# First conv1 pair in fp32 on raw inputs, small loads on a second queue, and the last group's closing layer worked by pairs

### What is the reference?

```python
# x [128,128,256], adj [128,128,128]; node count 128, width 256, all float32
h   = relu(bn1(conv1d_1tap(x.T)))                 # conv1: a 256x256 product, bn1 folded in
x_conv = relu(bn2(conv1d_17taps(h)) + x.T).T
s   = x @ w_se.T + b_se                           # 3 columns
A   = exp(-pairwise_dist(s)) * adj
x_nmp = A @ relu(x @ w_msg.T + b_msg)
# GRU cell on [x_conv, x_nmp] with state x
r, z = sigmoid(gates); n = tanh(gi_n + r * gh_n)
x = layernorm(x + (1 - z) * n + z * x)            # layer 0
x = layernorm(x + adj @ (x @ weight) + bias)      # layer 1
```

### What was edited?

- Start: conv1 of the first pair (q = 0) uses the loaded x and the scaled weights as fp32, without their splits; the splits of the weights are then needed from pair 1 on. The loads of bn1, the identity and the SE weights and bias move from SyncE's queue to ScalarE's. The raw weights lie where the high part of x of pair 0 would be. The rows of bn1's scale come ahead of those of its shift. High parts of the taps of pair 2 are taken before VectorE's last low parts of group 1.
- Middle steps: VectorE writes the normalised node rows (x2) before x's low part and u's low part.
- End: the four results of group 2 move from VectorE to ScalarE, two during the last gate and two near the end, with one more store. ScalarE's table load for the square root, and the low and high parts, statistics and scaled supports of the last group are put in the order of pairs (graphs 0 and 1, then 2 and 3).

```diff
+    x_at = upper.free[0][0]
     xp = [[sb(f"x_{part}_{i}", [P, KT, 2 * P], F32R) for part in ("high", "low")] for i in range(2)]
+    w_raw = over("conv1_raw", x_at, [P, KT, W_OUT], F32)
...
         def load_x(q):
-            if q >= 2:
-                sp.wait_ge(s_xl, q - 1)
+            if q == 2:
+                sp.wait_ge(s_c, 2)
+            elif q > 2:
+                sp.wait_ge(s_xl, q - 2)
...
         sp.dma_start(tdft[:], tap_dft).then_inc(s_tdft, 16)
         sp.dma_start(taps_in[0][:, 0:OFIRST], taps[:, 0:OFIRST]).then_inc(s_taps_first, 16)
-        sp.dma_start(bn[:, 0:4], bn1).then_inc(s_bn_in, 16)
-        sp.dma_start(ident[:], identity).then_inc(s_ident, 16)
         sp.dma_start(w_raw[:, :, 0:D], conv1_wT).then_inc(s_w_in, 16)
-        sp.wait_ge(s_pool, 5)
-        sp.dma_start(w_raw[:, :, D:D + SE], w_seT.rearrange("(k p) m -> p k m", p=P)[:, :, 0:SE]).then_inc(s_w_in, 16)
-        for row in (0, 32):
-            sp.dma_start(se_raw[row:row + 1, 0:SE], se_bias[0:SE].rearrange("s o -> o s")).then_inc(s_se_in, 16)
         sp.dma_start(taps_in[0][:, OFIRST:], taps[:, OFIRST:OSTEP]).then_inc(s_taps[0][0], 16)
         load_x(0)
...
-        for q in range(PAIRS):
-
-            pool.wait_ge(s_xh, q + 1)
+        for q in range(1, PAIRS):
+
+            pool.wait_ge(s_xh, q)
             pool.tensor_tensor(xp[q % 2][1][:], x[q % 2][:], xp[q % 2][0][:].bitcast(F32), ALU.subtract).then_inc(s_xl, 1)
...
         def x_high(q):
             act.wait_ge(s_x[q % 2], 16 * (q // 2 + 1))
-            if q >= 2:
+            if q == 2:
+                act.wait_ge(s_w, CONV1_SPLIT)
+            elif q > 2:
                 act.wait_ge(s_c, 2 * (q - 1))
...
-        taps_high(groups(0)[:OFIRST])
-        x_high(0)
-        taps_high(groups(0)[OFIRST:])
+        act.dma_start(bn[:, 0:4], bn1).then_inc(s_bn_in, 16)
+        act.dma_start(ident[:], identity).then_inc(s_ident, 16)
+        act.wait_ge(s_pool, 5)
+        act.dma_start(w_raw[:, :, D:D + SE], w_seT.rearrange("(k p) m -> p k m", p=P)[:, :, 0:SE]).then_inc(s_w_in, 16)
+        for row in (0, 32):
+            act.dma_start(se_raw[row:row + 1, 0:SE], se_bias[0:SE].rearrange("s o -> o s")).then_inc(s_se_in, 16)
+        taps_high(groups(0))
+        h_high(0)
         x_high(1)
-        h_high(0)
+        taps_high(groups(1)[:OFIRST + 1])
+        x_high(2)
+        taps_high(groups(1)[OFIRST + 1:])
         for q in range(PAIRS):
-            if q + 2 < PAIRS:
+            if 0 < q < PAIRS - 2:
                 x_high(q + 2)
             if q + 1 < PAIRS:
                 turns = tap_turns(q + 1)
-                if q == 0:
-                    taps_high(groups(1))
                 for b in range(2):
...
         dve.wait_ge(s_ident, 16)
-        dve.wait_ge(s_bn, 5)
         for n in range(2):
+            dve.wait_ge(s_bn, 3 + 2 * n)
             for k in range(KT):
                 at = n * D + k * P
                 dve.tensor_scalar(diag[:, at:at + P], ident[:], bn[:, n, k:k + 1], None, ALU.mult).then_inc(s_diag, 1)
-        taps_low(groups(0)[:OFIRST])
+        taps_low(groups(0)[:1])
+
+        dve.wait_ge(s_w_in, 32)
         dve.wait_ge(s_bc, 1)
-
-        dve.tensor_copy(bias[:, 0:D], b_bank[:, D:2 * D]).then_inc(s_w, 1)
+        for k in range(KT):
+            dve.tensor_tensor(w_raw[:, k, 0:D], w_raw[:, k, 0:D], scale_rows, ALU.mult).then_inc(s_w, 1)
+        taps_low(groups(0)[1:OFIRST])
+
+        dve.wait_ge(s_bc, 2)
         dve.wait_ge(s_se_in, 32)
+        dve.tensor_copy(bias[:, 0:D], shift_rows).then_inc(s_w, 1)
         dve.tensor_copy(bias[:, D:W_OUT], se_raw[:]).then_inc(s_w, 1)
-        dve.wait_ge(s_w, 5)
-        dve.tensor_tensor(bias[32:64, 0:D], b_bank[32:64, D:2 * D], bias[32:64, 0:D].bitcast(F32), ALU.subtract).then_inc(s_w, 1)
+        dve.wait_ge(s_w, SCALED + 2)
+        dve.tensor_tensor(bias[32:64, 0:D], shift_rows[32:64, :], bias[32:64, 0:D].bitcast(F32), ALU.subtract).then_inc(s_w, 1)
         dve.tensor_tensor(bias[32:64, D:W_OUT], se_raw[32:64, :], bias[32:64, D:W_OUT].bitcast(F32), ALU.subtract).then_inc(s_w, 1)
-        dve.wait_ge(s_w_in, 32)
-        for k in range(KT):
...
+        taps_low(groups(0)[OFIRST:])
+        chain = rounded_parts(dve, (s_w, SHIFT_ROWS), w[0][:], w[1][:], w_raw[:])
         assert chain[1] == CONV1_SPLIT
...
-        taps_low(groups(0)[OFIRST:])
         h_low(0)
-        taps_low(groups(1))
+        taps_low(groups(1)[:-1])
+        taps_in_high(2, 0)
+        taps_low(groups(1)[-1:])
+        taps_in_high(2, 1)
         h_low(1)
-        for n in range(len(OCHUNKS)):
-            taps_in_high(2, n)
...
         def conv1(q, batches=range(2)):
             i = q % 2
-            pe.wait_ge(s_xl, q + 1)
+            if q == 0:
+                pe.wait_ge(s_x[0], 16)
+                pe.wait_ge(s_w, SCALED)
+            else:
+                pe.wait_ge(s_xl, q)
+                pe.wait_ge(s_w, CONV1_SPLIT)
+            terms = [(xp[i][0], w[0]), (xp[i][0], w[1]), (xp[i][1], w[0])] if q else [(x[0], w_raw)]
             for b in batches:
                 wait(pe, s_hl, 2 * q + b - 2)
                 to = c_banks[(2 * q + b) % 3][:, 0:W_OUT]
-                n = 0
-                for l, r in ((0, 0), (0, 1), (1, 0)):
+                for n, (l, r) in enumerate(terms):
                     for k in range(KT):
-                        nc.tensor.matmul(to, xp[i][l][:, k, b * P:(b + 1) * P], w[r][:, k, :], start=n == 0, stop=False)
-                        n += 1
+                        nc.tensor.matmul(to, l[:, k, b * P:(b + 1) * P], r[:, k, :], start=n == k == 0, stop=False)
+                if q == 0:
+                    pe.wait_ge(s_w, SHIFT_ROWS)
                 nc.tensor.matmul(to, ones[:], bias[:], start=False, stop=True).then_inc(s_c, 1)
...
-        pe.wait_ge(s_diag, 2 * KT)
-        for n in range(2 * KT):
-            mm = nc.tensor.matmul(b_bank[:, n * P:(n + 1) * P], all_ones[:], diag[:, n * P:(n + 1) * P], start=True, stop=True)
-        mm.then_inc(s_bc, 1)
+        for n, to in enumerate((scale_rows, shift_rows)):
+            pe.wait_ge(s_diag, KT * (n + 1))
+            nc.tensor.matmul(to, all_ones[:], diag[:, n * D:(n + 1) * D], start=True, stop=True).then_inc(s_bc, 1)
         pe.wait_ge(s_taps[0][0], 16)
         taps_of(0, groups(0)[OFIRST:])
-        pe.wait_ge(s_w, CONV1_SPLIT)
         conv1(0)
...
-                    for batches in (range(GB),) if behind else (range(0, 2), range(2, 3)):
+                    for batches in (range(GB),) if now else (range(0, 2), range(2, GB)) if behind else (range(0, 2), range(2, 3)):
...
-                        if (m, k, part) == (GROUPS - 1, KT - 1, 0):
-                            act.activation(unread[:], eps[:, 0:1], ACT.Sqrt)
...
+                def results_beside(m, batches):
+
+                    act.wait_ge(S["yshift_beside"], 1)
+                    act.wait_ge(s_out, 16 * m)
+                    for b in batches:
+                        act.activation(res[:, b, :], y[:, b, :], ACT.Identity, bias=shift[:, 2, b:b + 1],
+                                       scale=rstd[:, 1, b:b + 1]).then_inc(S["res"], 1)
...
                 if behind and not now:
-                    u_high(g - 1, 1)
-                    for batches in result_parts(g - 1):
-                        deviations(0, "moments", "var", batches)
-                    support_high()
+                    u_high(g - 1, 1, 1)
+                    deviations(0, "moments", "var", range(0, 2))
+                    support_high(range(0, 2))
+                    deviations(0, "moments", "var", range(2, GB))
                     last_rows()
+                    support_high(range(2, GB))
+                    results_beside(g - 2, range(2, GB))
...
+                if ahead:
                     z_tanh(1)
+                elif now:
+                    z_tanh(1, 0)
+                    results_beside(g - 1, range(0, 2))
+                    u_high(g, 1, 0)
+                    z_tanh(1, 1)
+                    act.activation(unread[:], eps[:, 0:1], ACT.Sqrt)
...
-                if behind:
-
-                    for part, batches in enumerate(result_parts(g - 1)):
-                        dve.wait_ge(S["pe_uT"], g + part)
-                        norm_stats(0, lambda b: row_banks(now)[b // 2][:, (b % 2) * D:(b % 2 + 1) * D], "stats", "moments", g - 1, batches)
+                def node_moments(batches=range(GB)):
+                    dve.wait_ge(S["pe_uT"], g + (0 if now else batches.start // 2))
+                    norm_stats(0, lambda b: row_banks(now)[b // 2][:, (b % 2) * D:(b % 2 + 1) * D], "stats", "moments", g - 1, batches)
+
+                if behind and now:
+                    node_moments()
                 if now:
                     reset_and_sum(0)
-                if ahead and g >= 1:
-                    x_low(g + 1)
                 if behind:
...
-                        u_low(g - 1, 1)
                         dve.wait_ge(S["rstd"], g)
```

(68 more changed lines are left out.)

### What does the profiler show before the change?

The page is one execution under the profiler, slowest core; times in us unless marked ns, Lnnn a source line. Parts: engine busy times, 40 slices in busy tenths (PEclk is TensorE's granted clock), DMA queues, the critical chain, the costliest instruction groups (busy, mean ns, idle before and its releaser), DMA issues.

```text
span 274.6 us, 4249 instructions; the slowest of 8 cores (271.3 to 274.6 us)
## 1 busy us (share of the span) xinstructions
PE 261.2 (95%) x1520; PEld 228.7 (83%) x1520; DVE 198.8 (72%) x440; ACT 148.2 (54%) x266; POOL 86.7 (32%) x95
## 2 busy tenths in 40 slices
PE   7778999999999999999999999999999999999972
PEld 7677999998888888887888888888888888888971
DVE  0785777765356856955875878786979959998884
ACT  1445878776437843636756444647243753333363
POOL 1344677711476626010000026100083100390420
PEclk9999999999999999999999999999999999999999
DMA  6885355101877634266310041120400300003202
GB/s 126 225 177 132 75 162 158 51 0 29 250 250 230 192 104 159 85 179 167 103 55 0 0 153 50 31 75 2 134 19 2 115 0 0 4 1 115 79 0 76
DMA packets 18697, 25.84 MB, mean 94 GB/s; under 512 B 2036, under 2 KB 11892, under 8 KB 18676
## 3 DMA queue, kind: packets, MB, share of 16 engines
q1 hardware_dynamic: 18532, 25.44, 32.4%
q10 hardware_dynamic: 144, 0.13, 0.1%
HBM read 19.27 MB, written 6.29 MB: 93 GB/s over the span
## 4 chain that ended last, share of the span: by engine, by line
PE 72%; DVE 9%; DMA 8%; ACT 4%; issue 2%; SPq 2%; POOL 1%; DVEq 0%; ACTq 0%; POOLq 0%
PE gl_gate L1557 25%; PE gl_work L1557 14%; PE gl_gate L1579 10%; PE gl_work L482 5%; DMA tr_x<-xT 4%; PE gl_work L496 4%; PE gl_work L1579 3%; PE gl_gate L482 2%; DMA gl_spectra_in<-products_f 2%; PE gl_gate L463 2%; DMA x<-xT 2%; PE gl_work L1653 1%; PE gl_work L463 1%; DMA products_f<-yf_out 1%; PE gl_work L1666 1%
## 5 line engine op out<-in xcount | busy, mean ns | idle before, releaser
L922 POOL TENSOR_TENSOR gl_rstd<-gl_moments,gl_eps 128x4 f32<-128x4 f32 x3 | 1.7, 557 | 81.9 <-DVE gl_moments L1410 81.9
L753 POOL TENSOR_TENSOR hf_low<-spectra,hf_high 128x512 fp32r<-128x512 f32 x14 | 19.3, 1384 | 21.7 <-ACT hf_high L943 21.6
L323 POOL TENSOR_TENSOR tr_taps_low<-tr_taps,tr_taps_high 128x512 fp32r<-128x512 f32 (+1 forms) x11 | 17.1, 1558 | 13.8 <-DVE tr_taps_high L423 13.8
L379 DVE TENSOR_TENSOR taps_spectrum_low<-gl_work,taps_spectrum_high 128x448 fp32r<-128x448 f32 x24 | 14.9, 622 | 6.1 <-ACT taps_spectrum_high L343 6.0
L943 ACT ACTIVATE hf_high<-spectra 128x512 fp32r<-128x512 f32 x14 | 8.8, 631 | 17.5 <-PE gl_gate L1579 17.4
L1557 PE MATMUL gl_gate<-x_high,w_hh_high 128*128 128x512 f32 (+1 forms) x46 | 17.9, 389 | 0.0
L1557 PE MATMUL gl_gate<-gl_nmp_high,w_ih_high 128*128 128x512 f32 (+1 forms) x46 | 17.8, 386 | 0.0
L1557 PE MATMUL gl_gate<-x_low,w_hh_high 128*128 128x512 f32 (+1 forms) x46 | 17.6, 382 | 0.0
L1557 PE MATMUL gl_gate<-x_high,w_hh_low 128*128 128x512 f32 (+1 forms) x46 | 17.5, 381 | 0.0
L1557 PE MATMUL gl_gate<-gl_nmp_high,w_ih_low 128*128 128x512 f32 (+1 forms) x46 | 17.5, 380 | 0.0
L1557 PE MATMUL gl_gate<-gl_nmp_low,w_ih_high 128*128 128x512 f32 (+1 forms) x46 | 17.5, 380 | 0.0
(11 more groups left out here) (338 smaller groups left out, 890.4 us busy)
## 6 DMA issues: line engine op xcount, KB each, us to landing
products_f<-yf_out SPq DMA_DIRECT2D x16, 256.0 KB, 2.4
gl_spectra_in<-products_f SPq DMA_DIRECT2D x6, 512.0 KB, 4.0
tr_taps<-taps SPq DMA_DIRECT2D x7, 384.0 KB, 4.7
tr_taps<-taps SPq DMA_DIRECT2D x8, 256.0 KB, 3.7
tr_x<-xT SPq DMA_DIRECT2D x8, 256.0 KB, 4.4
x<-xT SPq DMA_DIRECT2D x4, 512.0 KB, 4.7
w_ih_raw<-w_ihT SPq DMA_DIRECT2D x4, 384.0 KB, 3.4
out<-gl_res SPq DMA_DIRECT2D x3, 512.0 KB, 3.0
```

What stands on the lines that cost most here:

```text
L323: pool.tensor_tensor(taps_low_in[q % 2][:, cut], taps_in[q % 2][:, cut], taps_high_in[:, cut].bitcast(F32), ALU.subtract).then_inc(s_il, 1)
L379: dve.tensor_tensor(weights_of(1, g), transformed(g), weights_of(0, g).bitcast(F32), ALU.subtract).then_inc(s_tl, 1)
L753: engine.tensor_tensor(hf[f % 2][1], spectra[:, :, 2 * f:2 * f + 2, :], hf[f % 2][0].bitcast(F32), ALU.subtract).then_inc(done, 1)
```

### How long did it take before?

| | |
|---|---|
| time, median of three | 276.41 us |
| profiled execution: its own time, its span | 276.36 us, 274.6 us |
| spans of the eight cores | 271.3 to 274.6 us |
| TensorE busy | 261.2 us, 95% |
| VectorE, ScalarE, GpSimd busy | 198.8, 148.2, 86.7 us |
| granted TensorE clock, eight cores | 0.993 to 1.0 |
| chain that ended last | TensorE 72%, VectorE 9%, DMA 8%, ScalarE 4% |

### Faster or slower?

New time over old: 0.9873, so faster.

The kernel after takes 273.1 us (median of four runs, 272.55 to 273.34), beside 276.38 us for the kernel before. The ratio is 0.9873, with a 95% interval of 0.9851 to 0.9895, so about 3.4 us are gone. The profiled execution took 272.94 us with a span of 271.1 us. TensorE was busy for 260.8 us, as before (261.2); what went is its waiting.

What follows compares the result with a forecast made beforehand. TensorE, busy for 95% of the span in program order, was taken as the bound, so its waiting at the start and what follows its last gate count. 276.4 - 3.2 (start) - 1.2 (end) = 272.0 us, range 270.4 to 273.8.

Steps and rivals of the forecast that it cites:

- The end, 1.2 us: After TensorE's last gate: two results moved to ScalarE and supports scaled 1.5 us earlier; 1.2 us kept as gain.
- The start, 3.2 us: Start: 3.8 us of TensorE waits less 0.5, plus about 0.3 for an earlier scale row, less about 0.4.
- three waits of TensorE on core 0: Start: 1.8 us for split conv1 weights, 0.7 for a taps spectrum, 1.3 for low taps; 0.5 us left of the last.
- The third, 0.7 us for a taps spectrum's low part: Start: this wait comes from ScalarE sitting 0.90 us for x of pair 2; three tap copies now go first.
- The allowance of 0.4 us for fp32 conv1 and VectorE's setup ahead of the taps: Start: about 0.4 us taken off the gain for fp32 conv1 and VectorE's setup ahead of group 1's taps.
- The first wait of the forecast: Start: TensorE's 1.8 us for split conv1 weights goes, since pair 0 needs no split and x's load is issued earlier.
- the way to a slower kernel: Start: late small loads and VectorE's longer setup hold TensorE's taps, giving 277.5 us; chance of slower 0.02.
- A gain at the start is carried through to the end.: Middle: TensorE has almost no waits there, so a gain at the start reaches the end.
- The order in which VectorE writes the node rows, worth nothing: Middle: the new order of node rows and x's low part should be worth nothing.

### Why was the prediction right in its range and too low by 1.1 us?

The forecast was 276.4 less 3.2 at the start and less 1.2 at the end, 272.0 us in a range of 270.4 to 273.8. Measured were 273.1 us, a ratio of 0.9873 (0.9851 to 0.9895). The main cause is that TensorE waits less at the start: with the start's changes alone the kernel took 0.9917 of the time before (about 2.3 us less), and TensorE's first product on the taps of pair 2, a point that all kernels pass early, came at 23.0 us on the mean core instead of 25.5. The end's changes, with the order of the node rows, took it to 0.9942 by themselves (0.9 to 2.3 us less). So the end was sized right, and the term of the start, 3.2 us, was too large: 2.5 us arrived at that point and about 2.3 us in the time.

- **The end, 1.2 us.** Right in its size. From the end of TensorE's last gate product to VectorE's last row it took 11.25 us before and 10.06 us after. Counted from there the last u came 0.75 us sooner (0.7 was said) and the adjacency products 1.5 us sooner (1.5 was said). Only the scaling of the supports came 1.2 us sooner where 1.5 was said. TensorE's wait for the scaled supports fell from 1.1 to 0.3 us.
- **The start, 3.2 us.** The forecast added up three waits of TensorE on core 0. Two of them are gone: 1.8 us for the split conv1 weights and 1.3 us for GpSimd's low taps. The third, 0.7 us for a taps spectrum's low part, was to go as well, since ScalarE no longer sits idle for x of pair 2 ahead of the tap copies; that cause went, and the wait still grew to 1.8 us. On core 0 the point where pair 2's taps begin moved by 3.8 us all the same, more than said, and part of that is luck. TensorE's first four matmuls on taps, which the change leaves alone, took 1.46 us there in the profile before and 1.00 us in the one after; in the profile after it is core 2 that has a slow beginning (1.83 us). Core 0 was the latest of the eight before (26.6 us, the others 24.1 to 26.3), and on the mean core the point moved by 2.5 us. The forecast read one core where the cores differ by 2.5 us.
- **The allowance of 0.4 us for fp32 conv1 and VectorE's setup ahead of the taps.** Too small, and this is the term that was mis-sized. The fp32 products cost 0.17 us for two graphs, but the setup made the wait of 1.8 us on every core. VectorE had the weights' split, two transform matrices' splits and h's low parts in front of the taps that TensorE's next product waited for, and one of those steps, the subtraction for the row transform's matrix, took 1.47 us instead of 0.42. With only this matrix's split put later the wait fell to 0.2 us on core 0 and the time to 0.9821 of before. The step's length alone is 1.0 us of the wait: with the small loads put back on SyncE's queue it took 0.42 or 0.43 us on two cores, where TensorE waited 0.8 and 0.7 us, and 1.46 or 1.47 us on the other six, where it waited 1.7 or 1.8. The Trainium skill, "SBUF — State Buffer", Who interferes with whom, says that a VectorE instruction with two SBUF inputs and a GpSimd instruction that reads SBUF exclude each other over one port. The trace agrees: 1.47 us where GpSimd's subtraction of x had begun 0.09 us before, 0.43 us where GpSimd was idle, and in the kernel before, where VectorE began 0.07 us ahead, 0.42 us for VectorE and 1.51 instead of 1.27 us for GpSimd. The first wait of the forecast had the same in it: on core 0 the cast of the conv1 weights took 1.55 us beside GpSimd's work on x and 0.42 us in the kernel after, so about 1 us of those 1.8 was this contention, which the change moved from one step to the next. The forecast had named VectorE's longer setup as the way to a slower kernel; it did set in, and cost less than the waits that went.
- **Where the early gain comes from.** The forecast gave it to the conv1 path, with the loads as a help. With the small loads alone moved the point came 1.3 us earlier and the time was 0.9957 of before; with all but the loads 1.6 us earlier and 0.991, where the whole change has 0.9873; both together 2.5 us. Each alone does over half, and they overlap: both bring conv1 of pair 0 forward (on core 0 from 14.44 us to 12.64 with the loads alone, 11.67 with all but the loads, 10.98 with both). The Trainium skill, "DMA: Bandwidth & Descriptors", Issuing engines are not separate DMA queues, says that a second issuing engine saves only the time that issuing takes. The timeline agrees: x of pair 0 was issued at 3.02 us instead of 5.03, as SyncE no longer had the five small loads in front, whose issue took 2.1 us together.
- **"A gain at the start is carried through to the end."** This step failed in part. Core 0 was 3.8 us ahead at the first tap of pair 2 and 2.4 us ahead at the last gate; the mean core 2.5 and 1.4 us. On core 0 most of the loss lies where the frequency products, written to memory, are read back: TensorE waited 0.7 and 0.2 us for the splits of what was read, against 0.2 us before. TensorE's first product on what was read back, and its first on the piece that lands last, in the kernel before and then in the kernel after:

```profile
122.99 0.39 PE L1557 MATMUL gl_work<-gl_yf_high,inv_high 128*128 128x512 f32 x1
...
125.61 0.40 PE L1557 MATMUL gl_work<-gl_nmp_high,inv_high 128*128 128x512 f32 x1
...
119.64 0.39 PE L1593 MATMUL gl_work<-gl_yf_high,inv_high 128*128 128x512 f32 x1
...
123.09 0.50 PE L1593 MATMUL gl_work<-gl_nmp_high,inv_high 128*128 128x512 f32 x1 [0.22 <-DVE gl_nmp_low L1322]
```

  So 3.35 us of lead became 2.52 there. Seven of the eight cores of the kernel after begin pair 2's taps within 0.4 us of each other, and six of those seven wait 0.3 to 0.7 us in the middle for something that comes from memory; core 2, 1.6 us later than they, has no such wait, and core 3 hasn't one either. The other profiles fit. With the start alone changed, and with the node rows' order undone, all eight cores come to that point within 0.7 us, and three and six of them wait 0.2 to 1.0 us in the middle for something from memory. In the kernel before, with the end alone, with the loads alone, with the loads put back and with the row matrix split later they are spread over 2.0 to 3.3 us, and at most two cores wait so, 0.4 us or less. That transfers of many cores at one moment make the reads late fits all of this, but it rests on one profile of each kernel, and no run changed the spread by itself; the cause stays open. The waits also make up only a part of the loss of 1.1 us on the mean core.
- **The order in which VectorE writes the node rows, worth nothing.** Not refuted. With it undone a wait for node rows of 0.4 to 1.0 us came back on three cores, but the time was 0.9842 of before (0.9779 to 0.9906), which shows no loss.

### What carries over to other kernels?

When work that an engine does once is pushed behind something urgent, look at what it then stands in front of: list that engine's next instructions in order, and price each beside what the other engines do at that moment (here 0.42 or 1.47 us for one subtraction). Read the start of a multi-core kernel on all cores, since the one in the page may be the latest by 1 to 2 us, and check a gain at two or three points further on before counting it at the end.

### What did the runs show of the hardware?

- A VectorE subtraction of 128x256 with both inputs in SBUF took 0.43 us while GpSimd was idle and 1.47 us when GpSimd's subtraction of x had begun 0.09 us before it. Where VectorE began 0.07 us ahead, it took 0.42 us and GpSimd's subtraction 1.51 us instead of 1.27. A cast of 128x512 took 0.43 us while GpSimd was idle and 1.76 us when it began 0.37 us after GpSimd's low taps of 1.84 us.
- Conv1 of two graphs as fp32 products took 1.99 us of TensorE with its bias rows, as three fp32r products of split parts 1.82 us. So TensorE's time is nearly the same, and the three products need the splits on top.
- The eight cores of one execution differ by 2.5 us at the first tap of pair 2 before the change, and by 2.0 us after, though they run the same program. Part of it arises in TensorE's first four matmuls on taps, which took from 0.92 to 1.83 us.
